# The first layer's polynomial on eight cores: the products c1*b and c2*b and the two sums with a as one operation each, a quarter added by ScalarE, av moved forward

### What does this kernel compute?

```python
forget_gate = sigmoid(x @ Wf + bf + 2.0)
input_gate  = sigmoid(x @ Wi + bi)
delta       = softplus(x @ Wd + bd) * 0.1
inp_r = delta_r * input_gate_r * (Br * x_r - Bi * x_i)
inp_i = delta_i * input_gate_i * (Br * x_i + Bi * x_r)
def step(h, _):          # 16 times, from h = 0
    Ah_r = Ar * h_r - Ai * h_i
    Ah_i = Ar * h_i + Ai * h_r
    return (fg_r * Ah_r + inp_r, fg_i * Ah_i + inp_i), None
x = x + concat(h_r, h_i)
```

### What does the change do?

c1M and c2M of one unit lie side by side and have two buffers each; c2M is computed as st - (d + 1/4), the sum by a new ScalarE step `dq` behind `sq`, so that both products with bank0 are one operation (`pM`) and both sums with bank1 are one (`sums`). nT stands ahead of w, av ahead of n1 and n2, m2 ahead of g. A constant 0.25 is set at the start. The core of the diff:

```diff
...
@@ -469,9 +470,9 @@
                 scale(j)
 
 
-V_ORDER = (("c1N", 0), ("c2N", 0), ("b4", 0), ("pN", 0), ("e4", 0), ("b", 0), ("v", 0), ("pM2", 0), ("a", 0), ("pM1", 0), ("beta", 0), ("alpha", 0),
-           ("w", 0), ("nT", 1), ("n1", 0), ("n2", 0), ("av", 0), ("g", 1), ("m2", 1), ("m1", 1), ("T2", 1))
-A_ORDER = (("TT", 0), ("D", 0), ("E", 0), ("st", 0), ("sq", 0), ("xn", 3), ("fi0", 2), ("t1", 1), ("tt", 1), ("fi1", 2), ("sp", 1), ("sT", 1))
+V_ORDER = (("c1N", 0), ("c2N", 0), ("b4", 0), ("pN", 0), ("e4", 0), ("b", 0), ("v", 0), ("a", 0), ("pM", 0), ("sums", 0),
+           ("nT", 1), ("w", 0), ("av", 0), ("n1", 0), ("n2", 0), ("m2", 1), ("g", 1), ("m1", 1), ("T2", 1))
+A_ORDER = (("TT", 0), ("D", 0), ("E", 0), ("st", 0), ("sq", 0), ("dq", 0), ("xn", 3), ("fi0", 2), ("t1", 1), ("tt", 1), ("fi1", 2), ("sp", 1), ("sT", 1))
 P_ORDER = (("fs", 2), ("S0", 0), ("S1", 0), ("c2M", 1), ("fm", 0), ("nt", 2), ("p", 2), ("d", 2), ("c1M", 2))
 FIRST_TURN, LAST_TURN = -3, UNITS + 2
 
@@ -498,11 +499,11 @@
             return ctx.enter_context(nc.semaphore(name))
 
         tab = [staged_tab(s, i) for i in range(2)]
-        NAMES = "fs p nt0 d0 nt1 d1 t1 c1M0 c1M1 tt st nT TT sT T2 sq c1N c2N c2M pN1 pN2 pM1 pM2 beta alpha".split()
+        NAMES = "fs p nt0 d0 nt1 d1 t1 c1M0 c2M0 c1M1 c2M1 tt st nT TT sT T2 sq c1N c2N pN1 pN2 pM1 pM2 alpha beta dq".split()
         tmp = sb("tmp", [P, len(NAMES), HALF])
-        fs, p, nt0, d0, nt1, d1, t1, c1M0, c1M1, tt, st, nT, TT, sT, T2, sq, c1N, c2N, c2M, pN1, pN2, pM1, pM2, beta, alpha = (
+        fs, p, nt0, d0, nt1, d1, t1, c1M0, c2M0, c1M1, c2M1, tt, st, nT, TT, sT, T2, sq, c1N, c2N, pN1, pN2, pM1, pM2, alpha, beta, dq = (
             tmp[:, i, :] for i in range(len(NAMES)))
-        nt, d, c1M = (nt0, nt1), (d0, d1), (c1M0, c1M1)
+        nt, d, c1M, c2M = (nt0, nt1), (d0, d1), (c1M0, c1M1), (c2M0, c2M1)
         xnT = [sb(f"xnT{i}", [P, SW, P]) for i in range(NG)]
         fi = [sb(f"fi{i}", [P, SW, 2 * C]) for i in range(NG)]
         m1, m2, n1, n2, vv, av, fm = (sb(n, [P, FULL]) for n in ("m1", "m2", "n1", "n2", "vv", "av", "fm"))
@@ -641,7 +642,7 @@
                     half(u, 1)
                 u = i + 2
                 if 0 <= u < UNITS:
-                    after(pe, v_done, vn("alpha", u - 1))
+                    after(pe, v_done, vn("sums", u - 1))
                     for bank in range(2):
                         pe.matmul(pD[:, bank, :], s["ones"][:, :], view(s["b_parts"][:, 2 * C:2 * C + 1], [0, 4], [1, C]), start=True, stop=False)
                         for w in range(4):
@@ -677,6 +678,8 @@
                     step("st", u, st, nt[u % 2], ACT.Square, bias=s["half"][:, :])
                     act.wait_ge(v_done, vn("T2", u))
                     step("sq", u, sq, T2, ACT.Square, bias=s["half"][:, :])
+                    after(act, p_done, pn("c2M", u - 1))
+                    step("dq", u, dq, d[u % 2], ACT.Identity, bias=s["quarter"][:, :])
                 u = i + 3
                 if 0 <= u < UNITS:
                     b = u % B
@@ -776,45 +779,41 @@
                     v.wait_ge(pe_bx, u + 1)
                     settled()
                     step("v", u, tts(w2c(VV), w2c(SP), banks(pT), ALU.mult))
-                    v.wait_ge(p_done, pn("c2M", u))
-                    settled()
-                    step("pM2", u, tsc(pM2, c2M, -0.25, bank0, ALU.add, ALU.mult))
                     settled()
                     step("a", u, tsc(bank1, pN1, 1.0, bank1, ALU.add, ALU.subtract))
+                    v.wait_ge(p_done, pn("c2M", u))
                     v.wait_ge(p_done, pn("c1M", u))
                     settled()
-                    step("pM1", u, tts(pM1, bank0, c1M[u % 2], ALU.mult))
-                    settled()
-                    step("beta", u, tts(beta, bank1, pM2, ALU.add))
-                    settled()
-                    step("alpha", u, tts(alpha, bank1, pM1, ALU.add))
-                    settled()
-                    step("w", u, tts(w2c(SP), pair(beta), w2c(VV), ALU.mult))
+                    step("pM", u, tts(two("pM1"), view(bank0, [0, 2], [1, HALF]), two(f"c1M{u % 2}"), ALU.mult))
+                    settled(0)
+                    step("sums", u, tts(two("alpha"), view(bank1, [0, 2], [1, HALF]), two("pM1"), ALU.add))
                 if 0 <= i + 1 < UNITS:
                     v.wait_ge(a_done, an("tt", i + 1))
                     v.wait_ge(p_done, pn("d", i + 1))
                     settled()
                     step("nT", i + 1, tsc(nT, d[(i + 1) % 2], 2.0, tt, ALU.mult, ALU.subtract))
                 if 0 <= u < UNITS:
+                    settled(1 if u + 1 < UNITS else 0)
+                    step("w", u, tts(w2c(SP), pair(beta), w2c(VV), ALU.mult))
+                    after(v, pe_fin, u)
+                    settled()
+                    step("av", u, tts(w2c(AV), pair(alpha), w2c(VV), ALU.mult))
                     after(v, p_done, pn("fm", u - 1))
-                    settled(1 if u + 1 < UNITS else 0)
+                    settled()
                     step("n1", u, tts(w2c(N1), w2c(SP), pair(Ar), ALU.mult))
                     settled()
                     step("n2", u, tts(w2c(N2), w2c(SP), pair(Ai), ALU.mult))
-                    after(v, pe_fin, u)
-                    settled()
-                    step("av", u, tts(w2c(AV), pair(alpha), w2c(VV), ALU.mult))
                 u = i + 1
                 if 0 <= u < UNITS:
                     Br, Bi = (tab[u // B % 2][:, k, :] for k in (3, 4))
-                    v.wait_ge(a_done, an("sp", u))
-                    settled()
-                    step("g", u, tts(wc(SP), wc(flat(pD[:, :, :])), fi[u % NG][:, :, C:2 * C], ALU.mult))
                     if u % B == 0:
                         v.wait_ge(t_in[u // B % 2], (u // B // 2 + 1) * 16)
                     v.wait_ge(pe_xn, u + 1)
                     settled()
                     step("m2", u, tts(w2c(M2), w2c(xn), pair(Bi), ALU.mult))
+                    v.wait_ge(a_done, an("sp", u))
+                    settled()
+                    step("g", u, tts(wc(SP), wc(flat(pD[:, :, :])), fi[u % NG][:, :, C:2 * C], ALU.mult))
                     settled()
                     step("m1", u, tts(w2c(M1), w2c(xn), pair(Br), ALU.mult))
                     v.wait_ge(a_done, an("E", u))
@@ -840,7 +839,7 @@
                 u = i + 2
                 if 0 <= u < UNITS:
                     fr, fim = fi[u % NG][:, :, 0:CH], fi[u % NG][:, :, CH:C]
-                    after(g, v_done, vn("av", u - 2))
+                    after(g, v_done, vn("n2", u - 2))
                     g.wait_ge(a_done, an("fi1", u))
                     step("fs", u, g.tensor_tensor(half(fs), fr, fim, ALU.add))
                 u = i
@@ -851,9 +850,9 @@
                 u = i + 1
                 if 0 <= u < UNITS:
                     g.wait_ge(a_done, an("st", u))
-                    g.wait_ge(p_done, pn("d", u))
-                    after(g, v_done, vn("pM2", u - 1))
-                    step("c2M", u, g.tensor_tensor(c2M, st, d[u % 2], ALU.subtract))
+                    g.wait_ge(a_done, an("dq", u))
+                    after(g, v_done, vn("pM", u - 2))
+                    step("c2M", u, g.tensor_tensor(c2M[u % 2], st, dq, ALU.subtract))
                 u = i
                 if 0 <= u < UNITS:
                     g.wait_ge(p_done, pn("S1", u))
@@ -868,7 +867,7 @@
                     if u % B == 0:
                         g.wait_ge(t_in[u // B % 2], (u // B // 2 + 1) * 16)
                     g.wait_ge(p_done, pn("fs", u))
-                    after(g, a_done, an("st", u - 2))
+                    after(g, a_done, an("dq", u - 2))
                     step("nt", u, g.tensor_tensor(nt[u % 2], fs, tab[u // B % 2][:, 0, :], ALU.mult))
                     step("p", u, g.tensor_tensor(half(p), fr, fim, ALU.mult))
                     g.wait_ge(p_done, pn("p", u))
@@ -876,7 +875,7 @@
                     step("d", u, g.tensor_tensor(d[u % 2], p, tab[u // B % 2][:, 2, :], ALU.mult))
                     g.wait_ge(a_done, an("t1", u))
                     g.wait_ge(p_done, pn("d", u))
-                    after(g, v_done, vn("pM1", u - 2))
+                    after(g, v_done, vn("pM", u - 2))
                     step("c1M", u, g.tensor_tensor(c1M[u % 2], t1, d[u % 2], ALU.mult))
 
 
@@ -1353,7 +1352,7 @@
         x1n = nc.dram_tensor("x1n", (B, H, R, K, C), F32).ap()
         with ExitStack() as c0:
             s.update({
-                "nident": sb("nident", [P, P], c=c0), "half": sb("half", [P, 1], c=c0), "minus": sb("minus", [P, 1], c=c0), "eps8": sb("eps8", [P, 1], c=c0), "ln_fold": sb("ln_fold", [P, 1], c=c0),
+                "nident": sb("nident", [P, P], c=c0), "half": sb("half", [P, 1], c=c0), "quarter": sb("quarter", [P, 1], c=c0), "minus": sb("minus", [P, 1], c=c0), "eps8": sb("eps8", [P, 1], c=c0), "ln_fold": sb("ln_fold", [P, 1], c=c0),
                 "first": sb("first", [P, sum(FIRST.values())], c=c0),
```

(3 more changed lines are left out.)

### What did one profiled run look like?

One profiled execution on the slowest core, in us unless ns is written; L12 is line 12 of the kernel. 1 busy time (PEld: TensorE's weight loads), 2 busy tenths in 40 slices (PEclk: granted clock), 3 DMA queues, 4 the chain that ended last, 5 costly groups with the idle time before them and its releaser, 6 DMA issues. The chain is left out here.

```text
span 1176.7 us, 12114 instructions; the slowest of 8 cores (1166.8 to 1176.7 us)
## 1 busy us (share of the span) xinstructions
PE 962.7 (82%) x3890; PEld 586.0 (50%) x3890; DVE 926.9 (79%) x1353; ACT 751.0 (64%) x898; POOL 656.1 (56%) x515
## 2 busy tenths in 40 slices
PE   5665258989989989989889897339999999969995
PEld 3222135555655555555555554124544444438985
DVE  2877719999999999999999999437788888644433
ACT  1778746777777777777777765104677667764442
POOL 0466545667677676676686676223344444417865
PEclk9778669999999999999999999758999999988998
DMA  6689770334342432524325140296777687329997
GB/s 209 238 276 316 265 243 2 116 125 147 116 148 81 168 140 81 165 94 160 116 99 174 54 138 36 96 204 152 164 188 185 145 190 185 94 72 246 317 304 222
DMA packets 123868, 190.34 MB, mean 162 GB/s; under 512 B 4146, under 2 KB 97228, under 8 KB 117662
## 3 DMA queue, kind: packets, MB, share of 16 engines
q1 hardware_dynamic: 123806, 189.58, 54.1%
HBM read 117.47 MB, written 72.09 MB: 161 GB/s over the span
## 5 line engine op out<-in xcount | busy, mean ns | idle before, releaser
L1036 PE MATMUL pC<-xn,tp 112*128 112x512 f32 x512 | 234.7, 612 | 0.3 <-DVE hs L1190 0.3
L1221 POOL TENSOR_SCALAR xn<-xg,rstd_x,nmr_x 112x1024 f32<-112x1024 f32 (+1 forms) x128 | 105.8, 846 | 174.5 <-PE pC L1036 115.8
L1036 PEld LDWEIGHTS pC<-xn,tp 112*128 112x128 f32 x512 | 96.6, 195 | 110.0 <-issue 107.2
L845 POOL TENSOR_TENSOR tmp<-fi 128x512 f32<-128x512 f32 x32 | 40.7, 1271 | 175.4 <-DVE av L806 162.3
L599 PE MATMUL pG<-first,xnT 128*128 128x256 f32 x512 | 134.6, 386 | 0.0
L1081 ACT ACTIVATE zt<-pC 64x512 f32<-64x512 f32 x128 | 75.9, 593 | 55.4 <-PE pC L1036 46.6
L1190 DVE TENSOR_TENSOR hs<-zt,pC 64x512 f32<-64x512 f32 x128 | 86.9, 679 | 30.3 <-ACT zt L1081 27.7
L1337 POOL TENSOR_TENSOR x1t<-x1t,b_o 128x512 f32<-128x512 f32 x64 | 80.8, 1297 | 53.2 <-DMA x1t<-x1n 53.2
L663 ACT ACT_TABLE_LOAD x62 | 79.5, 1283 | 46.9 <-POOL fm L863 46.3
L599 PEld LDWEIGHTS pG<-first,xnT 128*128 128x128 f32 x512 | 99.8, 195 | 18.9 <-issue 0.5
L608 PE MATMUL pT<-m,kept 128*128 128x512 f32 x192 | 96.1, 609 | 15.9 <-DVE m L819 15.9
(11 more groups left out here) (148 smaller groups left out, 2273.1 us busy)
## 6 DMA issues: line engine op xcount, KB each, us to landing
xg<-x SPq DMA_DIRECT2D x32, 896.0 KB, 7.3
stage<-tabs SPq DMA_DIRECT2D x16, 1280.0 KB, 5.6
stage<-in_x SPq DMA_DIRECT2D x8, 2048.0 KB, 11.8
stage<-in_x SPq DMA_DIRECT2D x32, 512.0 KB, 3.4
x<-ot SPq DMA_DIRECT2D x8, 2048.0 KB
x1t<-x1n SPq DMA_DIRECT2D x32, 512.0 KB, 10.3
out_y<-x1t SPq DMA_DIRECT2D x32, 512.0 KB, 8.5
tp<-in_taps SPq DMA_DIRECT2D x32, 448.0 KB, 4.1
```

What stands on the lines that cost most here:

```text
L1036: last = pe.matmul(pC[c // 2 % NPS][:, c % 2, :, :], tp[g % NTP][:, cc, dist, :], xn[g % 2][:, cc, :, :, dist:dist + K], start=dist == 0, ...
L1221: p.tensor_scalar(view(dst[:, 0, b, 0, to:to + 1], [K + 1, BLK], [BLK * B * (K + 1), CG], [1, k1 - k0]), src[:, :, b, :, k0:k1], rstd[0:KI ...
```

### How fast was the old version?

| | |
|---|---|
| median of 3 runs | 1176.4 us |
| the profiled execution's own time | 1178.89 us |
| its span (slowest core, core 7) | 1176.7 us |
| spans of the eight cores | 1166.8 to 1176.7 us |
| busy over the whole span: PE, DVE, ACT, POOL | 82%, 79%, 64%, 56% |
| 300 to 400 us (in layer 0): busy PE, DVE, ACT, POOL | 90.5, 99.0, 73.7, 70.0 of 100 us |
| granted TensorE clock, 300 to 400 us | 1.00 |

### What was predicted before the run?

VectorE, without an idle row, sets today's 17.84 us turn; afterwards a 19.0 us loop (6.3 from nT to g, 12.7 back to nT) adds 1.2 over about 31 turns, likely 34 us: 1210 us, range 1194 to 1220.

### What happened to the run time?

Run time went up by 4.7%.

The changed kernel takes 1232.17 us (median of 5 runs) against 1176.7 us: a ratio of 1.0469, 95% interval 1.045 to 1.0487, so 55 us slower. In some executions of any of these kernels the cores of one die or both show a lower granted clock and the time is 3% to 6% longer; the ratios leave those out. The profiled execution took 1231.73 us, its slowest core spans 1229.9 us.

The account below looks back on a forecast made before the run.

Parts of the forecast that it names:

- VectorE sets the end today: Layer-0 turns: VectorE has no idle row in a turn of 17.84 us, so what it executes sets the end.
- VectorE's own sum hardly moves: VectorE from pM2 to w: five half-width operations take 3.00 us; one half-width and two full-width ones, 3.0 again.
- A loop of 19.0 us through dq, c2M, fm, tt and nT closes: Layer-0 turns: late dq delays c2M through tt, which nT needs; a turn becomes 19.0 us, 1.2 more.
- From nT to g: 0.60 + 5 x 1.14: VectorE's part of the loop, from nT to g, takes 6.3 us.
- A little less, 34, is likely at the ends: Whole layer-0 stage: about 31 turns add some 36 us, likely 34 because turns at the ends are not full.
- TensorE has room: TensorE in the layer-0 turns: it has room in the longer turn; no size given.
- The route to 1173 us: ScalarE and GpSimd absorb late c2M while idle; shorter overheads save 0.1 us a turn, giving 1173 us; faster 0.08.

### Why was the prediction right about the loop and wrong about its length?

The forecast was 1210 us, between 1194 and 1220, and the kernel took 1232.2.

The main cause of the slowdown is dq's place on ScalarE. Behind sq it makes GpSimd's c2M start 2.19 us behind T2 where it started 0.45 behind it before. Everything that follows c2M in the turn (fm, the table load, fi0, t1, on, tt on ScalarE and c1M on GpSimd) comes later by that much, 1.74 us, and VectorE pays in two ways: it waits for tt (25.4 us in all), and its nT shares time with c1M (17.2 us in all). With dq alone moved to where ScalarE sat idle, the kernel took 1187.3 us and not 1232.2, against 1177.1 before. With VectorE's old order kept, too, the turn was 17.95 us with dq early and 19.13 with dq behind sq.

- VectorE sets the end today: right. Before, a turn was 17.84 us with VectorE 99% busy, and every change of a turn showed in the time: 1.67 us over 31 turns is 51.8 of the 53.2 us by which the span grew.
- "VectorE's own sum hardly moves" by merging: right. With the merged operations kept, VectorE's old order and dq early, the kernel took 1180.4 against 1177.1 us, a ratio of 1.0028 (1.0012 to 1.0044). The rows show the reason: five half-width operations took 3.00 us, one half-width and two full-width ones take 3.10, where sums waits for the products to settle and w for the sums. In the changed kernel nT stands between sums and w, and only the first of the two waits is there.
- A loop of 19.0 us through dq, c2M, fm, tt and nT closes: right in its mechanism, and in its length as long as nothing runs into it (its terms, as printed, add up to 18.94). With c1M kept out of nT's way, dq late, successive nT were 19.03 us apart in the turn shown, and the kernel took 1218.4 us.
- "From nT to g: 0.60 + 5 x 1.14": the sum for VectorE's part of the loop, and this is the step that failed. Its first term, 0.60 from nT to w, took nT at the length that it had beside an idle GpSimd. In the changed kernel nT started at 503.82 while c1M ran from 503.30 to 504.57, took 1.30 us instead of 0.68, and w started 1.22 us behind it and not 0.60. These 0.62 us a turn lie in the loop itself; with them it is 19.6 us, and most successive nT are 19.6 us apart (the mean of 19.51 takes in a first turn of 16.6). Of the 22 us between forecast and result this is the larger part: nT's durations add up to 17.2 us more than before, and with c1M held out of its way the kernel took 13.8 us less. The prediction had c2M and all that follows it late, and nT moved 1.14 us forward, and did not ask what each would then run beside.
- "A little less, 34, is likely at the ends", where 31 turns of 1.2 us gave 36: wrong way, and the rest of the miss. The loop without the collision gave 19.12 us a turn on the slowest core and 41 us over the kernel before, not 34.
- "TensorE has room": it held. VectorE waited for it once in these turns, 2.9 us. Its granted clock fell from 1.00 to 0.81 on one core and 0.95 on another, with the same turn on both.
- The route to 1173 us, in which ScalarE and GpSimd absorb the late c2M, did not happen: the 1.56 us that ScalarE was idle ahead of the table load and fi0 were already a wait for fm, so a later fm made them 2.66 us and did not use them up.

What makes nT longer is the simultaneous use of SBUF by the two engines, as far as the rows go. Where c1M starts first, nT ends 0.54 to 0.56 us behind it in every turn in which they overlap, whether the overlap is 0.2 us (nT 0.74 us), 0.75 us (1.30) or more (1.76), and is 0.68 to 0.69 us when c1M runs elsewhere. The Trainium skill, page "SBUF — State Buffer", section "Who interferes with whom", states: "A DVE instruction with two SBUF inputs contends with a GpSimd instruction that reads SBUF". By that rule nT (d and tt, both in SBUF) should be held by c1M, and sums (one input in PSUM) should not; the traces agree, with 1.30 us against 0.68 for nT, and 1.22 us for sums, 1.13 of them beside c1M. That the common trait is the SBUF reads is read off from which operations were stretched and which were not: no run gave nT itself an input in PSUM. A wait on shared data does not explain it: w holds c1M (2.09 us and not 1.27 with nT behind w and dq late), and the two neither read nor write the same data.

Still open: of the last 10 us between the kernel before and the run with dq moved, 7.5 lie in these 31 turns. They are read from its trace (T2 1.35 us behind m1 and not 1.13, nT 0.05 us longer) and were not taken apart one by one. That g behind m2 makes T2 late was not tried alone; it went when VectorE's whole old order came back.

### What carries over to other kernels?

Ahead of moving an operation, ask for each engine what the moved one will run beside, not only what it waits for: nT, with both inputs in SBUF, took 0.68 us away from c1M and 1.30 to 1.76 beside it. A helper step belongs where its engine is idle and its inputs have long been there, not behind a step that waits for the busiest engine: the same dq took 1.18 us a turn more in one place than in the other. And merging two half-width operations into a full-width one saves a little (1.14 us from start to start and not 2 x 0.60) and adds a wait where the next operation reads the result at once (1.25); here 3.00 us became 3.10.

### What did the runs show of the hardware?

- A held operation shows as a longer one, not as idle time: nT's row begins 0.03 us behind the end of tt, with no idle time for its being held, and its 1.30 us count as busy. VectorE was 93.5% busy in the changed kernel's window, of which about 3% is nT being held (0.61 of 19.51 us a turn).
- Whichever of the two starts first keeps its length or nearly so, and holding chains. In the first turn of the kernel before, nT started 0.01 us ahead of c1M: nT took 0.69 us and c1M 1.81. With nT behind w and dq late, w on VectorE started first and held GpSimd's c1M, from 1.27 to 2.09 us; c1M then held nT to 1.76 us.
- Undoing a collision by moving the other party can cost more than it: with dq early, c1M held back took nT's 0.05 us away but made the kernel 1194.5 us instead of 1187.3, since four GpSimd steps stand behind it.
